# A Mamba and mixture-of-experts layer: the restart column of the scan moved to ScalarE, and the decays of a unit issued in one piece

**Profile.** One profiled execution on the slowest core, in us unless ns is written; L12 is line 12 of the kernel. 1 busy time (PEld: TensorE's weight loads), 2 busy tenths in 40 slices (PEclk: granted clock), 3 DMA queues, 4 the chain that ended last, 5 costly groups with the idle time before them and its releaser, 6 DMA issues.

```text
span 1524.4 us, 17344 instructions
## 1 busy us (share of the span) xinstructions
PE 1258.1 (83%) x4966; PEld 919.9 (60%) x4966; DVE 1241.5 (81%) x1173; ACT 917.4 (60%) x2173; POOL 1202.3 (79%) x638
## 2 busy tenths in 40 slices
PE   3865484799988998789958997899978998989987
PEld 2642121577766767666747856676766767746556
DVE  6489885789868988879887988799887997987854
ACT  4543443576767785577666765686756675645531
POOL 0445889789997999878886888898987899997840
PEclk8568776899999999999988999999988999989989
DMA  4764454787696769676776858778786859556641
GB/s 170 257 223 159 153 204 136 259 231 246 188 341 196 238 168 297 210 239 195 223 253 187 257 151 255 236 230 246 219 269 194 259 157 317 191 194 198 194 153 55
DMA packets 153279, 325.81 MB, mean 214 GB/s; under 512 B 21576, under 2 KB 36304, under 8 KB 147808
## 3 DMA queue, kind: packets, MB, share of 16 engines
q1 hardware_dynamic: 133984, 272.91, 54.1%
q0 software_dynamic: 13056, 41.95, 12.0%
q10 hardware_dynamic: 6144, 9.83, 1.8%
HBM read 259.75 MB, written 39.71 MB: 196 GB/s over the span
## 4 chain that ended last, share of the span: by engine, by line
issue 24%; PE 23%; POOL 22%; DVE 14%; ACT 6%; DMA 2%; SPq 0%; DVEq 0%; ACTq 0%; POOLq 0%
PE prod L1133 17%; DVE state L1514 9%; POOL dbu L803 8%; POOL hxc L814 8%; POOL slot_x L790 4%; ACT state L914 1%; ACT late L1099 1%; PE prod L1185 1%; PE state L1133 1%; DVE hxc L1493 1%; DMA late<-moe 1%; PE prod L1323 1%; PE prod L1322 1%; DVE prod L1559 1%; POOL dtu L842 1%
## 5 line engine op out<-in xcount | busy, mean ns | idle before, releaser
L1514 DVE TENSOR_TENSOR_SCAN state<-state,carry,dbu 128x1024 f32<-128x1024 f32 (+1 forms) x320 | 616.2, 1926 | 128.4 <-ACT dbu L922 55.5
L803 POOL TENSOR_TENSOR dbu<-dtu,bb 128x1024 f32<-128x1024 f32 x256 | 623.7, 2443 | 35.6 <-DVE state L1514 33.9
L814 POOL TENSOR_TENSOR hxc<-hxc 128x1024 f32<-128x1024 f32 x155 | 372.6, 2404 | 130.3 <-DVE hxc L1493 124.5
L914 ACT ACTIVATE state<-dt,par 128x512 f32<-128x512 f32 (+1 forms) x512 | 349.1, 690 | 48.1 <-DVE hxc L1496 17.1
L1133 PE MATMUL prod<-late 128*128 128x256 f32 x1136 | 279.6, 405 | 60.9 <-ACT late L1099 31.3
L1133 PEld LDWEIGHTS prod<-late 128*128 128x128 f32 x1136 | 234.4, 209 | 102.1 <-issue 69.3
L1133 PE MATMUL prod<-xsT,late 128*128 128x256 f32 (+1 forms) x1248 | 265.3, 366 | 25.7 <-DVE xc L1593 11.4
L1133 PEld LDWEIGHTS prod<-xsT,late 128*128 128x128 f32 x1248 | 221.1, 195 | 70.7 <-issue 22.6
L1493 DVE TENSOR_TENSOR hxc<-state,cb 128x1024 f32<-128x1024 f32 x192 | 235.0, 1224 | 21.5
L1185 PE MATMUL prod<-hxc,ident 128*128 128x512 f32 x212 | 125.2, 726 | 65.0 <-DVE hxc L1496 51.3
L1099 ACT ACTIVATE late<-prod,b 128x256 f32<-128x256 f32 (+1 forms) x312 | 119.2, 447 | 33.6 <-PE prod L1133 32.9
(11 more groups left out here) (227 smaller groups left out, 1508.6 us busy)
## 6 DMA issues: line engine op xcount, KB each, us to landing
bb<-bc_rows SPq DMA_DIRECT2D x256, 256.0 KB, 5.5
cb<-bc_rows SPq DMA_DIRECT2D x256, 256.0 KB, 4.8
late<-moe SPq DMA_DIRECT2D x80, 512.0 KB, 5.4
late<-moe SPq DMA_DIRECT2D x40, 1024.0 KB, 6.1
hxc<-hxc POOLq DMA_DIRECT2D x36, 512.0 KB, 7.9
slot_x<-xc SPq DMA_DIRECT2D x18, 512.0 KB, 5.6
xs<-slot_x SPq DMA_DIRECT2D x31, 256.0 KB, 6.0
slot_y<-ys ACTq DMA_DIRECT2D x31, 256.0 KB, 5.5
```

What stands on the lines that cost most here:

```text
L803: nc.gpsimd.tensor_tensor(dbu[:, v % 3, :, :], dtu[:, n % 2, 2 * h:2 * h + 2, :], b, ALU.mult).then_inc(dbu_ready, 1)
L814: nc.gpsimd.tensor_tensor(hxc[:, to, :, :], hxc[:, to, :, :], hxc[:, piece, :, :], ALU.add).then_inc(summed, 1)
L914: last = nc.scalar.activation(state[:, banks[t if c is None else 0], skip:BT], dt[:, (2 * n + h) % 3, t, skip:BT], ACT.Exp, scale=par[:, a ...
L1514: nc.vector.tensor_tensor_scan(pair, pair, fresh, carry[:, n % 2, at:at + 1], ALU.mult, ALU.add).then_inc(scanned, 1)
```

**Starting point.**

| | before |
|---|---|
| median of 3 runs | 1528.8 us (1524.77 to 1528.98) |
| profiled execution, its time and its span | 1526.22 us, 1524.4 us |
| busy over the span: PE, DVE, POOL, ACT | 1258.1, 1241.5, 1202.3, 917.4 us |
| 426 to 1268 us (842 us): PE, DVE, POOL, ACT busy | 727.68, 722.96, 727.44, 574.86 us |
| granted TensorE clock in 426 to 1268 us | 0.94 |
| chain that ended last: issue, PE, POOL, DVE, ACT | 24%, 23%, 22%, 14%, 6% |

**Computes.**

```python
def _L0_attn_ref(x, ...):                       # x is the layer norm
    x = x + mamba_mixer(rmsnorm(x), ...)
    return x + silu(rmsnorm(x) @ mlp_w1.T) @ mlp_w2.T

def mamba_mixer(x, ...):
    xp, z = split(x @ in_proj_w.T)
    xc = silu(causal_conv4(xp) + conv_b)
    x_dbl = xc @ x_proj_w.T
    dt = softplus(x_dbl[..., :16] @ dt_proj_w.T + dt_proj_b)
    Bm, Cm = x_dbl[..., 16:32], x_dbl[..., 32:48]
    A = -exp(A_log)
    def step(h, ts):
        dt_t, B_t, C_t, u_t = ts
        dA = exp(dt_t[..., None] * A)
        h = h * dA + (dt_t * u_t)[..., None] * B_t[:, None, :]
        return h, einsum('bds,bs->bd', h, C_t)
    y = scan(step) + xc * D
    return (y * silu(z)) @ out_proj_w.T

def _L0_ffn_ref(x, ...):                        # top 2 of 8 experts
    w, idx = top_k(softmax(x @ gate_w + gate_b), 2)
    e = relu(x @ w1 + b1) @ w2 + b2             # per expert
    return sum(w * e[idx])

out = x + _L0_attn_ref(xn, ...) * silu(_L0_ffn_ref(xn, ...))
```

**Patch.** The multiplication on VectorE and its semaphore are gone. ScalarE now computes first decay times carry plus the first column in one activation, with the carry as the scale and the column as the bias. All decays of the next wide unit, its zero and its restart are issued at the even step; ScalarE's chores of the even and the odd step follow behind them. FD is no longer an event of VectorE.

```diff
-VECTOR_WORK = ("FD", "RO", "CV", "SL", "YE", "Z0", "Z1", "Z2", "Z3", "OU", "RC", "M1", "AD", "FI")
+VECTOR_WORK = ("RO", "CV", "SL", "YE", "Z0", "Z1", "Z2", "Z3", "OU", "RC", "M1", "AD", "FI")
...
-        restart = sb("restart", [P, 2, NS])
+        first_decay = sb("first_decay", [P, 2, NS])
...
                     if n >= 2:
                         act.wait_ge(dbu_ready, v + 1)
                         if s == 0:
-                            act.wait_ge(restart_ready, 2 * (n - 2) + h + 1)
-                        last = nc.scalar.activation(dbu[:, v % 3, 1, 0:1], dbu[:, v % 3, 1, 0:1], ACT.Identity,
-                                                    bias=restart[:, h, s:s + 1])
+                            act.wait_ge(first_decayed, 2 * (n - 2) + h + 1)
+                        at = s * DC + 2 * h + 1
+                        last = nc.scalar.activation(dbu[:, v % 3, 1, 0:1], first_decay[:, h, s:s + 1], ACT.Identity,
+                                                    scale=carry[:, n % 2, at:at + 1], bias=dbu[:, v % 3, 1, 0:1])
...
-                    if AHEAD <= i < NK - 2 and wide(i // 2 + 1):
-                        decay(ITEM[i // 2 + 1, None], i % 2)
+                    if AHEAD <= i < NK - 2 and i % 2 == 0 and wide(i // 2 + 1):
+                        decay(ITEM[i // 2 + 1, None])
                 elif kind == "A" and name[:2] == "FD":
                     h = int(name[2])
                     act.wait_ge(dt_ready, 2 * i + h + 1)
-                    nc.scalar.activation(restart[:, h, :], neg_a.rearrange("p (s c) -> p c s", c=DC)[:, 2 * h + 1, :], ACT.Exp,
+                    nc.scalar.activation(first_decay[:, h, :], neg_a.rearrange("p (s c) -> p c s", c=DC)[:, 2 * h + 1, :], ACT.Exp,
                                          scale=dt[:, (2 * i + h) % 3, 1, 0:1]).then_inc(first_decayed, 1)
...
-                elif kind == "A" and name[:2] == "FD":
-                    h = int(name[2])
-                    dve.wait_ge(carried, ITEMS_TO[(i - 1) * 2 * NS - 1])
-                    dve.wait_ge(first_decayed, 2 * (i - 2) + h + 1)
-                    nc.vector.tensor_tensor(restart[:, h, :], restart[:, h, :],
-                                            carry[:, i % 2, :].rearrange("p (s c) -> p c s", c=DC)[:, 2 * h + 1, :],
-                                            ALU.mult).then_inc(restart_ready, 1)
```

More of the change, by code:

```diff
@@ L501, in mamba_moe @@
         first_decayed = sem("first_decayed")
-        restart_ready = sem("restart_ready")
         summed = sem("summed")
```

**Predicted.** In the wide stretch no engine is saturated; TensorE, VectorE and GpSimd, each about 86% busy, hand units round a ring of scan, product, addition and decay. 1528.8 - 35 - 10 + 6 = about 1490 us, range 1468 to 1514 us.

**Effect.** Faster: a run takes 2.5% less time than it did.

The kernel after takes 1488.64 us (median of 4 runs, 1487.86 to 1491.0), the kernel before in the same comparison 1526.78 us: ratio 0.9754, 95% interval 0.973 to 0.9779, a gain of 38.1 us. The forecast was 1490 us.

The account below looks back on a forecast made before the run.

Parts of the forecast that it names:

- VectorE's ten small multiplications were held by GpSimd: Wide stretch, 410 to 1268 us: two-operand SBUF work of VectorE is held off by GpSimd; ten 128x16 multiplications take 53.4 us.
- How much of it lies on the path: Of 65.6 us VectorE gets back, only GpSimd's loss counts: 3.76 us in each of ten places, some 35 us.
- Issuing a unit's decays in one piece: Second decay issued without ScalarE's even-step chores in between: 10 us gained, 6 us taken off for later chores and blocking.
- the scan's wait for ScalarE: Scan waiting for the decay chain, 55.5 us in 31 places: should mostly go, much only shifting to GpSimd; 10 us counted.
- The cost side: Even-step chores come later and ScalarE may block on GpSimd's unfinished scaled input, holding up TensorE: 6 us taken off.
- The replacing operation: Restart operation on ScalarE: keeps its form (128x1) and should cost the same.
- The first term: VectorE loses its ten restart multiplications: some 35 us gained out of the 109.2 us GpSimd waits for products.
- the second: A unit's second decay issued without ScalarE's even-step chores in between: 10 us of gain against 6 us of cost.

**Why the forecast time was met, and which step of it was wrong.**

**The main cause: VectorE's ten small multiplications were held by GpSimd.** The forecast read this from the profile before: a 128x16 multiplication of two SBUF tensors lasted 7.11 us and ended with the last of three GpSimd operations that followed each other without a gap. That is what the runs show. The kernel after with ten such multiplications put back, of constants that wait for nobody, took 1522.72 us instead of 1488.64, and the ten took 56.2 us together; with one of the two inputs in PSUM the ten took 1.7 us together and the kernel 1487.81 us. The Trainium skill says in "SBUF — State Buffer", section "Who interferes with whom", that a VectorE instruction with two SBUF inputs contends with a GpSimd instruction that reads SBUF, and that one with at most one SBUF input, outside the two-port performance modes, does not. The 5.6 us and 0.17 us apiece agree with both halves.

**How much of it lies on the path: right in kind, a little small in size.** Of the 65.6 us that VectorE would get back, 53.4 us of work and 12.2 us of waiting in front of it, the forecast counted some 35 us, from what GpSimd lost after one stall (3.76 us, ten times, which is 37.6 us). With the restart moved to ScalarE and nothing else changed the kernel took 1485.7 us beside 1527.92 us, a gain of 42.2 us. The reading of the path holds: GpSimd's additions waited 109.2 us for VectorE's products before, 65.2 us in that run. One stall stood for ten, and that made the term too small. In the trace of the kernel before one multiplication passed and cost GpSimd nothing; behind four GpSimd waited 3.76 us, and behind five 5.08 or 5.09 us, 40.5 us in all. One row of either kind:

```profile
589.74 2.36 POOL L814 TENSOR_TENSOR hxc<-hxc 128x1024 f32<-128x1024 f32 x1 [3.76 <-DVE hxc L1493]
```
```profile
802.86 2.36 POOL L814 TENSOR_TENSOR hxc<-hxc 128x1024 f32<-128x1024 f32 x1 [5.09 <-DVE hxc L1493]
```

The rest of the 65.6 us was no gain. VectorE had slack for it: in that run it waits 82.6 us for ScalarE's decays, 55.5 us before.

**Issuing a unit's decays in one piece: the step that failed.** The forecast gave it 10 us of gain and 6 us of cost. Alone it cost 4.6 us: 1532.55 us beside 1527.92 us, ratio 1.0036 with the interval 1.0019 to 1.0053. Beside the moved restart the difference, 1488.64 us with it and 1485.7 us without, points the same way, but the intervals of the two ratios overlap (0.973 to 0.9779 and 0.9682 to 0.9751). The failure lies in taking the scan's wait for ScalarE, 55.5 us before, as worth something. Done alone, the change brought it down to 24.3 us; beside the moved restart, from 82.6 to 49.8 us. Neither made the kernel faster. GpSimd's wait for VectorE's products, the one that told the time, hardly moved: 111.1 for 109.2 us alone, 64.8 for 65.2 us beside the moved restart. The cost side was right in kind: ScalarE's chores come later and TensorE waits for them, 48.0 us with the one piece alone beside 34.4 us before, and 40.5 us in the kernel after beside 21.2 us with the decays split. What makes up the 4.6 us stays open. These waits may be the cause. But with the one piece alone all ten multiplications were held, where one of ten passed before, and GpSimd's waits behind them sum to 44.2 us instead of 40.5 us; that could be most of it. No run separates the two.

**The replacing operation was not free.** The forecast had it cost the same. The activation that takes both a scale and a bias from memory lasts 372 ns (median) where the one with a bias alone lasted 283 ns, 160 times, some 14 us more work for ScalarE (160 x 0.089 us). The Trainium skill, in "ScalarE: Activation LUTs", section "What ACT_TABLE_LOAD costs", puts each 128x1 scale or bias operand read through a pointer at about 93 ns. The 89 ns agree. ScalarE had room for that: the kernel with this longer operation and split decays is still 42.2 us faster than the one before.

So the sum met the time, 1490 us forecast and 1488.64 us measured, by luck: two misses cancelled. The first term was 7 us too small (35 for 42.2), and the second, counted as a net gain of 4 us, was a loss of some 3 to 5 us.

**What to carry to other kernels.**

When the same small operation takes 0.27 us once and 7.15 us another time in one trace, it may be waiting inside itself: lay the timelines of the other engines beside it and see with what its end coincides. Where GpSimd works almost without gaps, even a 128x16 VectorE operation on two SBUF tensors can cost microseconds (5.6 us here); read one operand from PSUM (0.17 us) or give the work to ScalarE (0.09 us more in each of 160 activations). And a long wait is worth taking away only if the engine that waits is the one the others wait for: here GpSimd waited 104 to 111 us for products in the three kernels of 1523 to 1533 us and 65 to 67 us in the three of 1486 to 1489 us, while the scan's wait for ScalarE was, if anything, longer in the faster three (50 to 83 us) than in the slower (24 to 56 us). To price a stall from a trace, add up all its occurrences instead of multiplying one.

**What the hardware showed that was not expected.**

A held VectorE operation is not let in between two operations of GpSimd that follow each other without a gap. The longest hold, in the kernel with ten multiplications of constants in SBUF, lasted through the rest of one operation and all of four more, 10.12 us, with GpSimd's operations at some 2.5 us each (2.64, 2.63, 2.63 and two in 4.90 us). The Trainium skill, in "SBUF — State Buffer", section "Summary: rules for kernel authors", says that the second one to issue is blocked until the first finishes. Here the measurement goes further, as it stayed blocked until the whole row of gapless operations had finished. The row ended when GpSimd had nothing left to do before an addition that needed VectorE's next product: behind nine of the ten multiplications of the kernel before, GpSimd then waited 3.76 to 5.09 us for it.

Where GpSimd turned to issuing a transfer after an arithmetic operation, VectorE mostly got in. So it was in the kernel before, where the shortest of the ten, 0.27 us, fell at such a place (timelines of VectorE and GpSimd, start and duration):

```profile
418.14 0.27 DVE L1547 TENSOR_TENSOR restart<-restart,carry 128x16 f32<-128x16 f32 x1
```
```profile
415.94 2.41 POOL L803 TENSOR_TENSOR dbu<-dtu,bb 128x1024 f32<-128x1024 f32 x1
418.26 0.79 POOL L822 DMA_DIRECT2D hxc<-hxc  x1
```

GpSimd's arithmetic ended at 415.94 + 2.41 = 418.35 us and VectorE's operation at 418.14 + 0.27 = 418.41 us. Of the ten multiplications of constants, five met such a place; four got in and one was held through it, to the end of the operation behind the transfer:

```profile
1085.36 5.56 DVE L1547 TENSOR_TENSOR extra<-par 128x16 f32<-128x16 f32 x1
```
```profile
1085.46 2.41 POOL L803 TENSOR_TENSOR dbu<-dtu,bb 128x1024 f32<-128x1024 f32 x1
1087.81 0.69 POOL L822 DMA_DIRECT2D hxc<-hxc  x1
1088.41 2.47 POOL L803 TENSOR_TENSOR dbu<-dtu,bb 128x1024 f32<-128x1024 f32 x1
```

Why that one was not let in stays open. How long one multiplication takes thus depends on where in GpSimd's row it falls.
